# Attention sums with the softmax weights as the stationary operand, and a split graph aggregation

**Trace summary.** One profiled execution on the slowest core, in us unless ns is written; L12 is line 12 of the kernel. 1 busy time (PEld: TensorE's weight loads), 2 busy tenths in 40 slices (PEclk: granted clock), 3 DMA queues, 4 the chain that ended last, 5 costly groups with the idle time before them and its releaser, 6 DMA issues.

```text
span 1571.1 us, 36911 instructions
## 1 busy us (share of the span) xinstructions
PE 1455.7 (93%) x14608; PEld 1260.3 (80%) x14608; DVE 1257.5 (80%) x2191; ACT 884.6 (56%) x1285; POOL 323.2 (21%) x251
## 2 busy tenths in 40 slices
PE   7999788887999999999999799859999999999996
PEld 6777566665668899999997644448899999999994
DVE  8999767765566788888888889877978888888885
ACT  5114377775345676677773345545566666666651
POOL 1000146650300000000004067734600000000050
PEclk9999989998999999999999889959999999999999
DMA  7650000005656788888884011029888888888793
GB/s 201 151 131 13 11 1 2 1 1 182 180 194 205 283 287 295 305 296 292 310 289 129 17 34 32 19 97 336 275 292 301 292 298 281 306 288 296 280 282 92
DMA packets 55556, 297.61 MB, mean 189 GB/s; under 512 B 14063, under 2 KB 14319, under 8 KB 32433
## 3 DMA queue, kind: packets, MB, share of 16 engines
q1 hardware_dynamic: 41761, 263.23, 49.1%
q0 software_dynamic: 13712, 33.26, 7.7%
HBM read 264.07 MB, written 32.34 MB: 189 GB/s over the span
## 4 chain that ended last, share of the span: by engine, by line
PE 71%; DVE 18%; POOL 3%; ACT 3%; issue 3%; DMA 1%; DVEq 0%; POOLq 0%; ACTq 0%; SPq 0%
PE ps L771 14%; PE ps L750 10%; PE ps L752 10%; PE ps L754 9%; PE ps L2403 5%; PE ps L2386 5%; DVE wl L1466 3%; DVE wl L1467 3%; POOL wl L1021 2%; PE ps L2515 2%; PE ps L2315 2%; PE ps L2201 2%; PE ps L783 2%; DVE wl L627 1%; PE ps L2301 1%
## 5 line engine op out<-in xcount | busy, mean ns | idle before, releaser
L750 PE MATMUL ps<-big,wh 128*128 128x176 f16 x2160 | 496.3, 240 | 8.2 <-DVE wl L627 6.2
L754 PE MATMUL ps<-big,wl 128*128 128x176 f16 x2160 | 496.4, 238 | 0.0
L752 PE MATMUL ps<-big,wh 128*128 128x176 f16 x2160 | 496.4, 238 | 0.0
L771 PE MATMUL ps<-big,wh 128*128 128x176 f16 x2160 | 262.7, 238 | 1.2 <-DVE big L661 1.2
L771 PE MATMUL ps<-big,wl 128*128 128x176 f16 x1080 | 248.9, 239 | 0.0
L627 DVE SCALAR_TENSOR_TENSOR wl<-ext,wh 128x2304 f16<-128x2304 f32 x90 | 229.7, 2552 | 1.3 <-issue 1.1
L627 DVE SCALAR_TENSOR_TENSOR wl<-raw,wh 128x2304 f16<-128x2304 f32 x90 | 229.5, 2550 | 0.0
L546 ACT ACTIVATE wh<-raw 128x2304 f16<-128x2304 f32 x90 | 190.4, 2117 | 59.2 <-PE ps L771 54.2
L750 PEld LDWEIGHTS ps<-big,wh 128*128 128x128 f16 x2160 | 208.7, 97 | 11.9 <-DVE wl L627 6.0
L546 ACT ACTIVATE wh<-ext 128x2304 f16<-128x2304 f32 x90 | 190.5, 2117 | 48.9 <-PE ps L771 35.0
L752 PEld LDWEIGHTS ps<-big,wh 128*128 128x128 f16 x2160 | 211.2, 98 | 0.2
(11 more groups left out here) (379 smaller groups left out, 2781.0 us busy)
## 6 DMA issues: line engine op xcount, KB each, us to landing
raw<-in_units SPq DMA_DIRECT2D x54, 1152.0 KB, 5.4
ext<-in_units SPq DMA_DIRECT2D x54, 1152.0 KB, 5.5
raw<-in_units SPq DMA_DIRECT2D x36, 1153.0 KB, 5.7
ext<-in_units SPq DMA_DIRECT2D x36, 1153.0 KB, 6.0
raw<-in_units_s SPq DMA_DIRECT2D x16, 769.0 KB, 4.5
ext<-in_units_s SPq DMA_DIRECT2D x16, 769.0 KB, 4.5
x_slots<-logs SPq DMA_DIRECT2D x1, 8976.0 KB
big<-x_slots POOLq DMA_DIRECT2D x17, 528.0 KB, 8.5
```

The source lines that it names most:

```text
L750: nc.tensor.matmul(o, wh[:, u % RING, w_], x_, start=c == 0 and m == 0, stop=False, skip_group_check=True)
L752: nc.tensor.matmul(o, wh[:, u % RING, w_], xTl[:, c, 0:ph.n], start=False, stop=False, skip_group_check=True)
L754: ins = nc.tensor.matmul(o, wl[:, u % RING, w_], x_, start=False, stop=c == KC - 1, skip_group_check=True)
L771: ins = nc.tensor.matmul(o, l_[:, u % RING, w_], r_, start=first and k == 0 and c % 2 == 0, stop=last and k == 2, skip_group_check=True)
```

**Starting point.**

| | us |
|---|---|
| median of three runs | 1574.85 (1572.22 to 1582.6) |
| profiled execution, its time | 1572.62 |
| profiled execution, span | 1571.1 |
| TensorE busy (matmuls) | 1455.7, 93% |
| TensorE weight loads | 1260.3, 80% |
| VectorE busy | 1257.5, 80% |
| ScalarE busy | 884.6, 56% |
| GpSimd busy | 323.2, 21% |

**Computes.**

```python
x = x + _L0_gnn_ref(_layernorm(x, axis=-1), edge_index, L0_gnn_W, L0_gnn_b)
x = x + _L0_ffn_ref(_layernorm(x, axis=-1)[None], ...)[0]
...
# in _L0_ffn_ref, H = 12 heads of hd = 64
xn = rmsnorm(x, norm1_w)
qkv = xn.reshape(b, s, H, hd).transpose(0, 2, 1, 3)
scores = jnp.einsum('bhqd,bhkd->bhqk', qkv, qkv) / np.sqrt(hd)
attn = jax.nn.softmax(scores, axis=-1)
ao = jnp.einsum('bhqk,bhkd->bhqd', attn, qkv)
attn_out = ao.transpose(0, 2, 1, 3).reshape(b, s, d)
out = x + attn_out
```

**Patch.** The turned weights become the stationary operand and a head's 64 value columns stream past them. Each query tile has 15 products: five key blocks times (weights high, values high), (weights high, values low), (weights low, values high). The sums come out with queries on the partitions, in two PSUM banks that the heads use in turn; the copy to SBUF and the product with `both` are gone. The buffer of turned weights is laid out by tiles, ten of them, and a tile is multiplied two steps after it was turned. The last two row tiles split only head 0 before the attention starts; the other heads follow in steps 0 to 2. The aggregation of tile 0 multiplies four node tiles before the last is split.

```diff
-        pT = ext[0:P, 0:6250].bitcast(F16).rearrange("p (s q k n) -> p s q k n", s=2, q=2, k=NT)
+        pT = ext[0:P, 0:6250].bitcast(F16).rearrange("p (s q k n) -> p s q k n", s=2, q=2 * NT, k=NT)
...
+        def weighted(h):
+            return bank(6 + h % 2)[0:P, 0:NT * HD].rearrange("p (t e) -> p t e", t=NT)
+        def weighted_row(h, t):
+            return weighted(h + 1 if h == H - 1 and t == NT - 1 else h)[:, t, :]
...
             def weight_low(n):
-                h, t = divmod(n, NT)
                 pool.wait_ge(s_whi, n + 1)
-                own = slice(t * P, (t + 1) * P)
-                nc.gpsimd.tensor_tensor(pT[:, 1, h % 2, :, own], key_blocks(n), pT[:, 0, h % 2, :, own],
+                nc.gpsimd.tensor_tensor(pT[:, 1, n % (2 * NT), :, :], key_blocks(n), pT[:, 0, n % (2 * NT), :, :],
                                         ALU.subtract).then_inc(s_wlo, 1)
...
             def weight_high(n):
                 act.wait_ge(s_wTv, 2 * n + 2)
-                if t == 0 and h >= 2:
-                    act.wait_ge(s_mpv, (h - 1) * NT)
-                nc.scalar.activation(pT[:, 0, h % 2, :, t * P:(t + 1) * P], key_blocks(n), ACT.Copy).then_inc(s_whi, 1)
-            def sum_out(h):
-                act.wait_ge(s_mpv, h * NT + NT)
-                if h:
-                    act.wait_ge(s_mback, h)
-                nc.scalar.activation(outT, bank(6, 2)[:, 0:T], ACT.Copy).then_inc(s_mout, 1)
+                if n >= 2 * NT:
+                    act.wait_ge(s_mpv, n - 2 * NT + 1)
+                nc.scalar.activation(pT[:, 0, n % (2 * NT), :, :], key_blocks(n), ACT.Copy).then_inc(s_whi, 1)
             side_out(0)
-            heads_high(NT - 1, 1, H)
-            row_out(NT - 1)
+            heads_high(NT - 2, 1, H)
             for n in range(H * NT):
                 weights(n)
+                if n == 0:
+                    heads_high(NT - 1, 1, H)
+                if n in (1, 2):
+                    row_out(NT - 3 + n)
...
-                if more_:
+                if t + 2 < NT:
                     row_weighted_1(t + 1)
                     dve.wait_ge(s_vh, 2 * t + 1)
                     heads_low(t, 0, H)
-            dve.wait_ge(s_vh, 2 * NT - 1)
-            heads_low(NT - 1, 0, 1)
+                elif more_:
+                    row_weighted_1(t + 1, 0, HD)
+            for t in (NT - 2, NT - 1):
+                dve.wait_ge(s_vh, 2 * t + 1)
+                heads_low(t, 0, 1)
...
             def fin(h):
-                dve.wait_ge(s_mback, h + 1)
+                dve.wait_ge(s_mpv, h * NT + NT)
                 dve.wait_ge(s_mrec, h + 1)
...
-                nc.vector.tensor_tensor(outn, bank(7)[0:P, 128:128 + NT * HD].rearrange("p (t e) -> p t e", t=NT),
-                                        cols[:, 4 + h % 2, :].unsqueeze(2).to_broadcast([P, NT, HD]), ALU.mult)\
-                    .then_inc(s_mfin, 1)
+                nc.vector.scalar_tensor_tensor(out=outn, in0=weighted(h), scalar=ROOT,
+                                               in1=cols[:, 4 + h % 2, :].unsqueeze(2).to_broadcast([P, NT, HD]),
+                                               op0=ALU.mult, op1=ALU.mult).then_inc(s_mfin, 1)
...
                 if n:
                     weights_out(n - 1)
-                if t == 1 and h >= 2:
-                    fin(h - 2)
+                if t == NT - 1 and h:
+                    fin(h - 1)
...
-            pe.wait_ge(s_nl, NL_H[NT - 1] + 1)
+            pe.wait_ge(s_nl, NL_H[NT - 2] + 1)
+            pe.wait_ge(s_aggv, 3)
+            for n0, n1 in ((0, BANK), (BANK, D)):
+                aggregate(0, n0, n1, 0, NT - 1)
+            pe.wait_ge(s_nl, NL_H[NT - 1] + 1)
+            for n0, n1 in ((0, BANK), (BANK, D)):
+                ins = aggregate(0, n0, n1, NT - 1, NT)
...
-            def weighted_chunk(h, t):
-                if t == 0:
-                    if h:
-                        pe.wait_ge(s_mout, h)
-                        pe.wait_ge(s_mfin, h)
-                    pe.wait_ge(s_wlo, h * NT + NT)
-                v = vst[t][:, h, 0:2, :].rearrange("p c e -> p (c e)")
-                for s in range(2):
-                    for n0, n1 in ((0, BANK), (BANK, T)):
-                        ins = nc.tensor.matmul(bank(6, 2)[:, n0:n1], v, pT[:, s, h % 2, t, n0:n1],
-                                               start=t == 0 and s == 0, stop=t == NT - 1 and s == 1)
+            def tile_weighted(n):
+                h, t = divmod(n, NT)
+                if t == 0 and h >= 2:
+                    pe.wait_ge(s_mfin, h - 1)
+                if n == H * NT - 1:
+                    pe.wait_ge(s_mfin, H - 1)
+                pe.wait_ge(s_wlo, n + 1)
+                for k in range(NT):
+                    for a, b in ((0, 0), (0, 1), (1, 0)):
+                        ins = nc.tensor.matmul(weighted_row(h, t), pT[:, a, n % (2 * NT), k, :], vst[k][:, h, b, :],
+                                               start=k == a == b == 0, stop=k == NT - 1 and a == 1)
                 ins.then_inc(s_mpv, 1)
-            def sum_back(h):
-                pe.wait_ge(s_mout, h + 1)
-                for t in range(NT):
-                    ins = nc.tensor.matmul(bank(7)[0:P, 128 + t * HD:128 + (t + 1) * HD], outT[:, t * P:(t + 1) * P],
-                                           both[:, :], start=True, stop=True)
-                ins.then_inc(s_mback, 1)
...
-            for n in range((H + 1) * NT + 2):
+            for n in range(H * NT + 3):
...
-                if t == 1 and h >= 2:
-                    sum_back(h - 2)
-                if 1 <= h <= H:
-                    for k in ((), (), (0,), (1, 2), (3, 4))[t]:
-                        weighted_chunk(h - 1, k)
+                if n >= 3:
+                    tile_weighted(n - 3)
```

More of the change, by code:

```diff
@@ L200, in bass_gnn_moe_stack @@
         xw = ext[0:P, 0:NT * D].rearrange("p (t d) -> p t d", t=NT)
-        outT = region(big, 5715, T)
         outn = big[0:P, 6340:6340 + NT * HD].rearrange("p (t e) -> p t e", t=NT)
-        pT = ext[0:P, 0:6250].bitcast(F16).rearrange("p (s q k n) -> p s q k n", s=2, q=2, k=NT)
+        pT = ext[0:P, 0:6250].bitcast(F16).rearrange("p (s q k n) -> p s q k n", s=2, q=2 * NT, k=NT)
         ident16 = sb("ident16", [128, 128], F16)
-        both = sb("both", [128, HD])
         raw32 = raw01[0:P, :, :].rearrange("p a n -> p (a n)")
@@ L371, in bass_gnn_moe_stack @@
         s_mpv = sem("s_mpv")
-        s_mout = sem("s_mout")
-        s_mback = sem("s_mback")
         s_mrec = sem("s_mrec")
@@ L998, in _ @@
                 h, t = divmod(n, NT)
-                if t == 3 and h >= 2:
+                if t == 1 and h >= 2:
                     head_joined(h - 2)
@@ L1138, in _ @@
                 act.wait_ge(s_var, count["sq"])
-                if t + 1 < NT:
+                if t + 2 < NT:
                     heads_high(t, 0, H)
                     row_out(t)
-            heads_high(NT - 1, 0, 1)
+                else:
+                    heads_high(t, 0, 1)
             def side_out(h):
@@ L1185, in _ @@
                     side_out(h + 1)
-                if t == 0 and h >= 2:
-                    sum_out(h - 2)
                 if h in (6, 10):
@@ L1191, in _ @@
                     squares((h - 6) // 4, t)
-            sum_out(H - 2)
             weight_high(H * NT - 1)
@@ L1197, in _ @@
             nc.scalar.activation(early[:, :], least[:, :], ACT.Sqrt)
-            sum_out(H - 1)
             fence(act, F_MHA)
@@ L1526, in _ @@
             nc.vector.tensor_copy(ident16[:, :], ident[:, :])
-            for a in range(2):
-                nc.vector.tensor_scalar(both[64 * a:64 * a + 64, :], ident[64 * a:64 * a + 64, 64 * a:64 * a + 64],
-                                        ROOT, None, ALU.mult)
             dve.wait_ge(s_small, 48)
@@ L1600, in both_roots_asked, with row_weighted_1 @@
                     .then_inc(s_var, 1)
-            def row_weighted_1(t):
-                return nc.vector.scalar_tensor_tensor(out=xw[:, t, :], in0=xres[:, t, :], scalar=mv[:, t, 0:1],
-                                                      in1=vec[:, 1, :], op0=ALU.subtract, op1=ALU.mult)
+            def row_weighted_1(t, n0=0, n1=D):
+                return nc.vector.scalar_tensor_tensor(out=xw[:, t, n0:n1], in0=xres[:, t, n0:n1], scalar=mv[:, t, 0:1],
+                                                      in1=vec[:, 1, n0:n1], op0=ALU.subtract, op1=ALU.mult)
             def heads_low(t, h0, h1):
@@ L1692, in fin @@
                     dve.wait_ge(s_madd, h)
-                nc.vector.tensor_tensor(outn, bank(7)[0:P, 128:128 + NT * HD].rearrange("p (t e) -> p t e", t=NT),
-                                        cols[:, 4 + h % 2, :].unsqueeze(2).to_broadcast([P, NT, HD]), ALU.mult)\
-                    .then_inc(s_mfin, 1)
+                nc.vector.scalar_tensor_tensor(out=outn, in0=weighted(h), scalar=ROOT,
```

(51 more changed lines are left out.)

**After the run.** New time over old: 0.9922, so faster.

Eleven runs of each kernel on the same chips gave a median of 1576.95 us before (1570.75 to 1582.6) and 1563.64 us after (1561.18 to 1570.09). The ratio is 0.9922, 95% interval 0.9907 to 0.9938: 0.78% less, some 12.3 us; the two medians differ by 13.3 us. The one profiled execution of the changed kernel took 1568.1 us, span 1566.5 us, one of its slower ones.

What follows compares the result with a forecast made beforehand. The prediction took TensorE to set the pace in the attention's twelve heads. From 1574 us it took some 4 us for the heads (0.3 us each) and 4.5 us for the edges: about 1565 us, range 1558 to 1572.

Steps and rivals of the forecast that it cites:

- The wait and the turn: In each head: TensorE's 0.77 us wait for ScalarE's copy and its 1.17 us turning back disappear, 1.94 us.
- 75 x 63 ns = 4.8 us replace 2.6 us of products: In each head: 75 short products, paced by weight loads of 63 ns, take 4.8 us where twenty took 2.6 us.
- The products are spread evenly: In each head: one tile of products per step fills the short step that waits on the exponential, about 0.6 us saved.
- The edges: At the attention's start and end: earlier aggregation, less splitting before head 0, shorter last sums; together about 4.5 us saved.
- 1.75 + 1.8 forecast: Before head 0: up to 1.75 us idle from earlier aggregation, about 1.8 us from shrinking the last two rows' splitting.
- 1.39 had been given as the bound: At the attention's end: last sums skip ScalarE and TensorE, saving at most the 1.39 us that VectorE idled.
- The way to the other side: In the heads: tiles wait for GpSimd's 1.3 us low half, 16 us more, about 1581 us; no chance of its own.
- The feed-forward passes afterwards simply start earlier: After the attention: these passes are TensorE's and only start earlier; no saving of their own was counted.

**Why the prediction was right, and which of its steps were off.**

The kernel went from 1576.95 to 1563.64 us, ratio 0.9922 (0.9907 to 0.9938). The forecast was 1565 us from a base of 1574. That the two times lie so close is in part luck: the base was 3 us too low, and the saving was 8.5 us in the forecast where 12.3 us by the ratio and 13.3 us between the medians were measured. Inside a head two terms were too large, in opposite directions, and a third was too small.

**The main cause.** The gain comes from spreading the weighted products evenly over the steps of a head (a step is one query tile), which the new form allows, and to a lesser part from the shorter start and end; not from cheaper products. In the pair of traces the attention ended 12.37 us earlier, 7.33 us of it between the first scores and the last turned weights. A head fell from 12.18 to 11.50 us, and it takes three measured parts to get there. With only ScalarE's copy and TensorE's turning back left out, the old kernel took 11.20 us per head: -0.98. With the 75 new products in the places of the 20 old ones, and no copy or turn, it took 12.83 us: +1.63, and the whole kernel was slower than before, ratio 1.0039 (1.0014 to 1.0064). With the same 75 products one tile per step it is 11.50 us: -1.33. Without the last part the change would have been a loss. The old products, moved as little as one block of five from a full step to an empty one, gave 0.53 of the 0.68 us by themselves, 11.65 us per head.

**Why the place counts.** In the full heads two neighbouring steps take at least 3.8 us together, 1.9 us each, however few products TensorE has in them; a step that holds more than fits is as long as TensorE's work (2.2 us with two old blocks). The pair took 3.80 us with no product in either (1.58 + 2.22 us in the old kernel without copy and turn, 1.09 + 2.71 us in the new one with its products bunched), 3.79 us with one old block in one of them, and 3.80 and 3.84 us with ten instead of fifteen new products in each. In the trace this is a round over three engines: VectorE's copy of turned weights at 246.38 us, ScalarE's high half at 247.28 and exponential at 248.00, TensorE's scores at 248.92 and turning behind them, VectorE's copy two steps on at 250.16. The weighted products are outside this round. Scores and turned weights need 1.1 us of TensorE a step, so by these numbers about 0.8 us of products (an estimate) ride free in every step, and what a full step has over that is paid. The old form multiplies a key block with all 625 queries, so it needs the whole head's weights first, and it stood in three of five steps. The new one needs one query tile. It costs more, and almost all of it fits: in the same 110 us TensorE waited 14.4 us before and 4.5 us after.

**The wait and the turn, 1.94 us per head, go away altogether.** They went, but the head shed only 0.98 us. The rest turned into waiting for the exponential, 11.1 us in 110 us where there had been 3.9. The prediction let TensorE set the pace in all of a head's steps, and in those without products it does not; this is the term that was mis-sized most.

**75 x 63 ns = 4.8 us replace 2.6 us of products.** Right in kind and close in size. The 64-column products came every 61 ns, 0.92 us for fifteen, 4.6 us a head; in the places of the old ones they lengthened it by 1.63 us against the 2.2 that were summed. Part of the difference is the old products: 2.6 us came from the 1.01 us for which eight loads are shown as busy, but from the start of the eight to the next scores it is 1.13 us (243.25 to 244.38), so the twenty took 2.8 us. The pitch had been read from products of 16 columns, 63 ns: 48 more columns cost nothing. The section "Back-to-back issue gap" of "TensorE: Matmul & The Clock Gate" in the Trainium skill gives products of 1 to 64 columns one common row: about 60 cycles, which is a floor of about 25 ns, or about 62 ns per matmul where hardware decode is off. That they share a price agrees with this trace, and of the two figures the measured 61 ns lies beside the second; no run here shows which way of decoding was on, nor whether the load or the product sets the 61 ns. The section "LDWEIGHTS (loading the stationary operand)" of the same page of the Trainium skill puts a load at its columns over 1.2, by which 125 columns are an estimated 104 ns; here single loads are shown with 138 ns, overlap, and come every 61 ns, and the measurement decides.

**The products are spread evenly, about 0.6 us.** The right mechanism at less than half its size: 1.33 us, as putting the products back in their old places showed. Since the wait and the turn were overrated by 1.0 us, the products by 0.6 us, and the spreading underrated by 0.7, the head came out at 0.3 us saved where 0.68 was measured; first scores to last turned weights, 7.33 us instead of some 4.

**The edges, "together about 4.5 us".** The aggregation started without its 1.75 us wait, and the way to the first scores became 3.71 us shorter, against 1.75 + 1.8 forecast: 1.97 us up to the counts turned behind the aggregation and 1.74 us after them. With the start of the attention put back as it had been, both parts at once, the changed kernel took 3.81 us more there and 0.79 us more in the first head, which had not been counted: a 1.02 us pass of ScalarE over the last row tile then stands ahead of the first exponential. So the edges at the start are worth 4.6 us. At the end 1.43 us were saved; 1.39 had been given as the bound, because VectorE's weighting of the rows ends there in either form. The end is as long, 15.13 us, with the products bunched and five tiles left over.

**The way to the other side** was that each tile would wait for its own low half from GpSimd, 16 us in all. It did not happen: from 206 to 316 us TensorE waited for VectorE's copy alone; GpSimd's low half shows only once the heads run out, two waits of 1.2 us together, where the kernel before had one of 1.5 us.

**The feed-forward passes afterwards simply start earlier.** Mostly: of the 12.37 us, 1.31 us were lost again in the next stage, which ran its first products at the lower clock (see the end), and in the second layer's experts the two traces were only 4.5 us apart, which is left unexplained; the timed runs give 12.3 us over all.

**What to carry to other kernels.**

In a software pipeline of several engines, read the length of every step and not the period alone. Where short steps wait and long ones do not, moving work can bring more for its size than removing it: one old block of about 0.56 us moved gave 0.53 us a head, and 1.94 us of wait and turn left out gave 0.98. Here the slowest round, from one copy of turned weights to the next but one, took 3.8 us, and work outside such a round was free up to its length. A form of a product that costs more can win if it needs less of its input at once and so can stand where the engine waits. For products of few columns, count the products, since those of 64 and of 16 columns came every 61 and 63 ns here, each with its own weight load.

**What the runs showed of the hardware that had not been expected.**

The clock at the end of the attention had not been reckoned with. In the changed kernel TensorE has no work from 337.5 to 347.1 us, and the granted clock was 0.50 from 337 to 360 us, the lower of the two levels, 1.2 GHz. In the kernel before it had no work from 353.2 to 359.5 us, a shorter stretch, and the next stage ran at 0.50 from 359 to 363 us but at 0.84 and 0.73 in the nine us after that. The windows of the kernel after (us, us of the stretch, busy time of the engines, granted clock, share and GB/s of the DMA):

```profile
337.00:343.00 6.00, 0.42 (x4) 0.29 (x3) 5.68 (x16) 3.10 (x12) 0.00 (x0) 0.50 0.00 0
343.00:350.00 7.00, 2.73 (x12) 2.37 (x12) 1.79 (x9) 4.46 (x15) 0.00 (x0) 0.50 0.80 306
350.00:356.00 6.00, 3.53 (x16) 3.14 (x17) 3.97 (x4) 6.00 (x9) 0.00 (x0) 0.50 0.51 194
```

Of the 12.37 us by which the attention ended earlier, 11.05 were left after the first layer's experts, and all of the loss had come before the gate's logits. From the first turned row of the stage to these it was 12.60 us before (359.47 to 372.07) at a granted clock of 0.71, and 13.91 us after (347.10 to 361.01) at 0.53. Two groups of weight loads make up the 1.31 us, twelve transposes and the 18 products up to the logits. Before:

```profile
366.35 2.01 PEld L2350 LDWEIGHTS ps<-ident,xf 125*128 125x128 f32 x12 [2.72 <-ACT xf L1232]
368.33 0.36 PEld L2386 LDWEIGHTS ps<-big,wh 128*128 128x128 f16 x2
```

After:

```profile
353.98 2.37 PEld L2351 LDWEIGHTS ps<-ident,xf 125*128 125x128 f32 x12 [2.54 <-ACT xf L1226]
356.33 0.36 PEld L2387 LDWEIGHTS ps<-big,wh 128*128 128x128 f16 x2
...
361.01 3.66 PEld L2359 LDWEIGHTS ps<-g,big 128*125 128x125 f16 x60
```

The transposes took 1.98 us at a clock of 0.61 before and 2.35 us at 0.50 after, the products 3.74 and 4.68 us: 0.37 and 0.94 us more, with the same instructions in both.
